# ScalarE takes all evictions of the transposed cross probabilities, the cross scores go ahead of the sums, and half of the router moves to the next step

### What does this kernel compute?

```python
# self attention: 16 heads of 64, soft cap 50, causal, gated
sim = 50 * tanh((q * 64 ** -0.5) @ k.T / 50); sim = where(causal, -max, sim)
out = softmax(sim) @ v * sigmoid(x @ w_gates)
x = layernorm(x + out @ w_out)
# cross attention to 77 context rows: 16 heads of 8
logits = (x @ wq + bq) @ (ctx @ wk + bk).T / sqrt(8) + mask * -1e9
x = layernorm(x + softmax(logits) @ (ctx @ wv + bv) @ wo + bo)
# mixture of 8 experts of width 512, the best one for each token
probs = softmax(x @ Wr); e = argmax(probs)
x = layernorm(x + max(probs) * (gelu(x @ W1[e] + b1[e]) @ W2[e] + b2[e]))
```

### What does the change do?

1. ScalarE, not VectorE, copies the second half (`g` = 2, 3) of the transposed cross probabilities out of PSUM, behind its tanh and exponentials of the first two head groups and ahead of its copies of q and k. TensorE's transpose of `xrec8` waits for these copies, before and after.
2. TensorE computes the cross scores ahead of the sums of the self attention's probabilities, and VectorE masks all four groups of cross scores ahead of the reciprocal of those sums.
3. For the seven groups of four batches the router's second part (`place`, the positions, the row ends and the router's exponential) runs one step later, between other work, and its logits lie in another bank. The last two groups stay as they were.
4. The table of the first 20 expert tiles is no longer computed in one piece at the end of step 30 but in three: at the end of step 30, in the middle of step 31, and at its end. Rows are sent by a slightly different plan.

```diff
+LATE = 7
+def router_at(g):
+    return (6, 2 * P) if g < LATE else (5, 0)
...
-        count = min(waiting - sent, 1 if n < B - 2 else 2)
+        count = min(waiting - sent, 1 if n < B - 1 else 2)
         ready = sent + count
-        if n - 2 in GROUP_OF:
+        if n < B and n - 3 in GROUP_OF:
+            waiting = n - 2
+        elif n >= B:
             waiting = n - 1
-        plan[n] = (sent, ready, waiting if n >= B else ready)
+        plan[n] = (sent, ready, waiting if n >= B - 1 else ready)
...
 # ScalarE
                     exped(0)
                     exped(1)
+                if has(n, 2, B + 1):
+                    for g in (2, 3):
+                        at_least(act, xpT_ready, 4 * r + g + 1)
+                        nc.scalar.copy(xprobsT[:, 4 * g:4 * g + 4, :],
+                                       ps[0:S2, 2 + g, :].rearrange("p (h i) -> p h i", h=4)).then_inc(xpT_b_kept, 1)
+                if n < B and n - 3 in GROUP_OF:
+                    exped_router(n - 3)
                 keep_qk(0)
                 keep_qk(1)
...
-                if r in GROUP_OF:
-                    g, first, size = GROUP_OF[r]
-                    act.wait_ge(one_hot_done, g + 1)
-                    nc.scalar.activation(r_exp[:, 0:size, :], r_low[:, 0:size, :], ACT.Exp).then_inc(r_exp_done, 1)
+                if n >= B and r in GROUP_OF:
+                    exped_router(r)
...
 # VectorE
-                if has_r:
-                    for g in (2, 3):
-                        at_least(dve, xpT_ready, 4 * r + g + 1)
-                        dve.tensor_copy(xprobsT[:, 4 * g:4 * g + 4, :],
-                                        ps[0:S2, 2 + g, :].rearrange("p (h i) -> p h i", h=4)).then_inc(xpT_b_kept, 1)
...
                     dve.tensor_copy(xrecT[:], ps[:, 5, P:2 * P]).then_inc(xrecT_kept, 1)
+                if n < B and n - 3 in GROUP_OF:
+                    positions(n - 3)
+                if n == B - 1:
+                    first_table()
+                if has_r:
                     dve.wait_ge(xrecT_kept, r + 1)
...
                     dve.tensor_copy(x1T[:], ps[:, 4, 0:P]).then_inc(x1T_kept, 1)
+                if n < B and n - 3 in GROUP_OF:
+                    row_ends(n - 3)
...
+                if has_x:
+                    masked(0)
+                    masked(1)
+                    masked(2)
+                    masked(3)
                 if has_s:
                     over_sums()
                     with_gates()
-                if has_x:
-                    masked(0)
-                    masked(1)
                 if has_r:
...
-                if has_x:
-                    masked(2)
-                    masked(3)
...
+                if n == B - 2:
+                    first_counts()
+                if n == B - 1:
+                    first_done()
+                if n >= B and r in GROUP_OF:
+                    positions(r)
...
-                if n == B - 2:
-                    first_table()
...
 # TensorE
+                def place(last):
+                    g, first, size = GROUP_OF[last]
+                    rb, r0 = router_at(g)
+                    pe.wait_ge(one_hot_done, g + 1)
+                    if g < LATE:
+                        at_least(pe, y_kept, n)
...
                 if has_s:
                     scores(2)
+                if n < B and n - 3 in GROUP_OF:
+                    place(n - 3)
...
                 project_qk(3)
-                if has_s:
-                    sum_probs()
                 if has_x:
                     at_least(pe, qkv1_kept, m + 1)
...
                 if has_s:
+                    sum_probs()
                     weigh(0)
                     weigh(1)
...
                     transpose_probs(0, m)
-                if r in GROUP_OF:
-                    pe.wait_ge(one_hot_done, g + 1)
...
+                if n >= B and r in GROUP_OF:
+                    place(r)
```

More of the change, by code:

```diff
@@ L644, in step, with exped_router @@
                     exped(1)
+                def exped_router(last):
+                    g, first, size = GROUP_OF[last]
+                    act.wait_ge(one_hot_done, g + 1)
+                    nc.scalar.activation(r_exp[:, 0:size, :], r_low[:, 0:size, :], ACT.Exp).then_inc(r_exp_done, 1)
+                if has(n, 2, B + 1):
[5 more added lines that the diff above has]
+                    exped_router(n - 3)
                 keep_qk(0)
@@ L815, in over_xsums, with positions, row_ends @@
                     dve.reciprocal(xrec[:], xsum[:]).then_inc(xrec_done, 1)
-                if has_r:
-                    for g in (2, 3):
-                        at_least(dve, xpT_ready, 4 * r + g + 1)
-                        dve.tensor_copy(xprobsT[:, 4 * g:4 * g + 4, :],
-                                        ps[0:S2, 2 + g, :].rearrange("p (h i) -> p h i", h=4)).then_inc(xpT_b_kept, 1)
+                def positions(last):
+                    g, first, size = GROUP_OF[last]
+                    rb, r0 = router_at(g)
+                    k = slice(first % ROWS, first % ROWS + size)
+                    dve.wait_ge(place_ready, g + 1)
+                    G.link(dve.tensor_tensor(r_at[:, 0:size, :],
+                                             ps[:, rb, r0 + P:r0 + P + size * NE].rearrange("p (b e) -> p b e", e=NE),
+                                             placed[:].unsqueeze(1).broadcast_to([P, size, NE]), ALU.add))
+                    dve.tensor_tensor(placed[:], ps[:, rb, r0 + P + 64:r0 + P + 64 + NE], placed[:],
+                                      ALU.add).then_inc(place_kept, 1)
+                    G.mark(dve.tensor_scalar(kept_rows[:, k, TOKEN], kept_rows[:, k, TOKEN], float(ROWS * P), None, ALU.add))
+                def row_ends(last):
+                    g, first, size = GROUP_OF[last]
+                    k = slice(first % ROWS, first % ROWS + size)
+                    dve.wait_ge(one_hot_done, g + 1)
+                    G.need()
+                    G.mark(dve.tensor_tensor(r_pos[:, 0:size, :], r_at[:, 0:size, :], one_hot[:, 0:size, :], ALU.mult))
+                    dve.wait_ge(r_exp_done, g + 1)
+                    G.mark(dve.tensor_reduce(r_sum[:, 0:size], r_exp[:, 0:size, :], AX.X, ALU.add))
+                    G.need()
+                    G.mark(dve.tensor_reduce(pos_f[:, 0:size], r_pos[:, 0:size, :], AX.X, ALU.add))
+                    G.mark(dve.reciprocal(kept_rows[:, k, PROB], r_sum[:, 0:size]))
+                    G.need()
+                    dve.tensor_copy(pos_i[:, k], pos_f[:, 0:size]).then_inc(row_done, 1)
+                    G.end()
                 if has_x:
@@ L903, in step @@
                     g, first, size = GROUP_OF[r]
-                    lg = ps[:, 5, 0:size * NE].rearrange("p (b e) -> p b e", e=NE)
+                    rb, r0 = router_at(g)
+                    lg = ps[:, rb, r0:r0 + size * NE].rearrange("p (b e) -> p b e", e=NE)
                     key = falling[:].unsqueeze(1).broadcast_to([P, size, NE])
@@ L947, in step @@
                     S.end()
[L949 to L961, removed]
+                if n >= B and r in GROUP_OF:
+                    row_ends(r)
                 if isinstance(n, int) and n == B:
@@ L992, in table, with first_counts @@
                     table_done, 1)
-            def first_table():
+            def first_counts():
                 dve.wait_ge(place_kept, groups_before(B - 4))
@@ L1002, in first_table, with first_done @@
                 T.mark(dve.tensor_scalar(jump[:], full[:], -float(P), float(REGION), ALU.mult, ALU.add))
-                T.link(dve.tensor_tensor_scan(full_end[:], ones[:, 0:NE], full[:], 0.0, ALU.mult, ALU.add))
+                T.mark(dve.tensor_tensor_scan(full_end[:], ones[:, 0:NE], full[:], 0.0, ALU.mult, ALU.add))
+            def first_table():
+                T.need()
                 table(full_end, None, 0, N_FULL)
+            def first_done():
                 T.link(dve.tensor_tensor(first_of[:], full_end[:], full[:], ALU.subtract))
@@ L1211, in sum_probs @@
                     at_least(pe, y_kept, n)
+                    at_least(pe, place_kept, groups_before(n - 2))
                     for g in range(4):
@@ L1261, in transpose_probs @@
                         last.then_inc(xpT_ready, 1)
+                def place(last):
+                    g, first, size = GROUP_OF[last]
+                    rb, r0 = router_at(g)
+                    pe.wait_ge(one_hot_done, g + 1)
+                    if g < LATE:
+                        at_least(pe, y_kept, n)
+                    marks = one_hot_b[:, :, :].rearrange("p b e -> p (b e)")
+                    mm(ps[:, rb, r0 + P:r0 + P + size * NE], before_b[:], marks[:, 0:size * NE], start=True, stop=(size == 1))
+                    for b in range(1, size):
+                        mm(ps[:, rb, r0 + P + b * NE:r0 + P + size * NE], ones_b[:], marks[:, 0:(size - b) * NE],
+                           start=False, stop=(b == size - 1))
```

(12 more changed lines are left out.)

### What does the profiler show before the change?

The page is one execution under the profiler, slowest core; times in us unless marked ns, Lnnn a source line. Parts: engine busy times, 40 slices in busy tenths (PEclk is TensorE's granted clock), DMA queues, the critical chain, the costliest instruction groups (busy, mean ns, idle before and its releaser), DMA issues.

```text
span 776.1 us, 21882 instructions
## 1 busy us (share of the span) xinstructions
PE 686.7 (88%) x8095; PEld 592.7 (76%) x8095; DVE 540.6 (70%) x1499; ACT 420.8 (54%) x865; POOL 263.7 (34%) x464
## 2 busy tenths in 40 slices
PE   4999899999999999999999999999999867777993
PEld 4777777777777777777777787778778656777993
DVE  2267777777777776777677767776777766846673
ACT  4666555565556555655565546564655443634551
POOL 5122221233323322333233333333333331464775
PEclk9999999999999999999999999999999988988997
DMA  8100000000000000000000000000000004353660
GB/s 225 47 7 14 7 14 8 17 12 17 11 18 11 18 11 17 11 18 11 16 13 17 11 11 18 17 12 11 17 11 11 19 1 117 101 170 104 182 170 18
DMA packets 34206, 29.77 MB, mean 38 GB/s; under 512 B 9529, under 2 KB 27689, under 8 KB 34104
## 3 DMA queue, kind: packets, MB, share of 16 engines
q1 hardware_dynamic: 26216, 13.89, 6.9%
q10 hardware_dynamic: 5616, 10.23, 4.6%
q0 software_dynamic: 2272, 4.27, 1.6%
HBM read 22.95 MB, written 5.87 MB: 37 GB/s over the span
## 4 chain that ended last, share of the span: by engine, by line
PE 65%; DVE 20%; issue 6%; ACT 4%; POOL 3%; DMA 1%; POOLq 0%; ACTq 0%; DVEq 0%
PE ps L1190 12%; PE ps L1154 10%; PE ps L1250 8%; PE ps L1260 7%; DVE logits L791 6%; PE ps L1286 4%; PE ps L1215 4%; PE ps L1205 4%; DVE rsum L774 4%; PE ps L1242 3%; PE ps L1091 3%; PE ps L1105 2%; ACT logits L668 2%; POOL out L479 1%; DVE logits L804 1%
## 5 line engine op out<-in xcount | busy, mean ns | idle before, releaser
L546 POOL COPY xrec<-xrec 128x128 f32<-128x128 f32 x32 | 9.2, 286 | 277.0 <-DVE xrec L815 277.0
L413 POOL TENSOR_SCALAR_AFFINE_SELECT probs<-probs 128x512 f32<-128x512 f32 x128 | 80.7, 653 | 54.6 <-ACT probs L625 54.6
L1190 PE MATMUL ps<-x_hi,w_hi 128*128 128x256 f32 x256 | 82.0, 320 | 10.0 <-DVE w_lo L1048 7.9
L619 ACT ACTIVATE probs<-ps 128x512 f32<-128x512 f32 x128 | 69.5, 595 | 37.8 <-PE ps L1154 37.4
L1260 PE MATMUL ps<-ident,logits 128*77 128x128 f32 x512 | 75.5, 295 | 12.7 <-ACT logits L668 11.6
L679 ACT COPY attnT<-ps 128x512 f32<-128x512 f32 x64 | 37.5, 586 | 82.3 <-PE ps L1228 80.0
L1260 PEld LDWEIGHTS ps<-ident,logits 128*77 128x77 f32 x512 | 61.2, 159 | 26.8 <-ACT gate_t L684 20.2
L1154 PE MATMUL ps<-qT,kT 64*128 64x128 f32 x1024 | 80.8, 302 | 0.9 <-ACT b1T L574 0.9
L1154 PEld LDWEIGHTS ps<-qT,kT 64*128 64x128 f32 x1024 | 67.8, 202 | 10.6 <-issue 8.7
L625 ACT ACTIVATE probs<-probs 128x512 f32<-128x512 f32 x128 | 73.8, 634 | 0.0
L1190 PE MATMUL ps<-x_hi,w_lo 128*128 128x256 f32 x256 | 73.7, 288 | 0.0
(11 more groups left out here) (184 smaller groups left out, 1615.7 us busy)
## 6 DMA issues: line engine op xcount, KB each, us to landing
w<-in_W ACTq DMA_DIRECT2D x39, 256.0 KB
trow<-scratch SPq DMA_DIRECT2D x39, 66.0 KB, 2.7
xT_sb<-in_xT SPq DMA_DIRECT2D x16, 128.0 KB, 2.1
x_sb<-in_x SPq DMA_DIRECT2D x32, 64.0 KB
w_sb<-in_W SPq DMA_DIRECT2D x4, 512.0 KB, 6.2
wqkv_sb<-in_w_qkv SPq DMA_DIRECT2D x3, 512.0 KB, 5.6
ctx_sb<-in_ctxT SPq DMA_DIRECT2D x32, 38.5 KB, 1.8
scratch<-nobody_row SPq DMA_DIRECT2D x8, 132.0 KB, 2.8
```

The lines of the kernel that those rows point to most:

```text
L413: return pool.affine_select(out=out_ap, in_=in_ap, pattern=pattern, compare_op=op, fill=fill, base=base, channel_multiplier=cm)
L619: nc.scalar.activation(probs[g][:], ps[:, g % 2, :].rearrange("p (h i) -> p h i", h=4), ACT.Tanh, scale=1.0 / (DH ** 0.5 * SOFTCAP)).then_ ...
L1190: last = mm(ps[:, bank, c * 2 * P:(c + 1) * 2 * P], ws[a][:, e:e + P], xs[b][pair][:], start=(t == 0), stop=(t == 2))
```

### How fast was the old version?

| What | Value |
|---|---|
| measured, median of 3 | 772.57 us |
| the profiled execution's own time | 777.84 us |
| span of its trace | 776.1 us |
| busy: PE, DVE, ACT, POOL | 88%, 70%, 54%, 34% |
| chain that ended last | PE 65%, DVE 20%, issue 6%, ACT 4% |
| a step with no router, 327.17 to 346.01 | 18.84 us, PE busy 17.62, clock 1.00 |
| the next, with the router's logits at its end, 346.01 to 365.02 | 19.01 us |
| the one behind it, 365.02 to 386.85 | 21.83 us, PE busy 19.57, clock 0.92 |
| stage 600 to 650, the end of self attention | PE busy 36.48 of 50 us, clock 0.87 |

### What did the forecast say?

The prediction took TensorE to bound the steps, so that any wait added to its fixed order is paid in full. Its terms, +25 - 3 - 18 + 1 = +5 us, gave 777.5 us, range 765 to 789.

### What happened to the run time?

Change in run time: +2.6%.

The changed kernel took 793.82 us (median of four runs, 792.73 to 795.53) beside 772.42 us for the kernel before (four runs): a ratio of 1.0258, with a 95% interval of 1.0218 to 1.0298 (the ratios are estimated over the runs, and are not exactly those of the medians). By the medians it is 21.4 us slower; 5 us were forecast.

The account below looks back on a forecast made before the run.

Parts of the forecast that it names:

- the end of self attention: Steps 30 and 31: the 4.97 us wait shrinks to about 2.1, step 30 gets one that size, rows scattered later: +1 us.
- The copies: ScalarE's copies end near 332.45, so the transpose of `xrec8` waits about 0.85 us more in each of 30 steps: +25 us.
- The fear that the clock might fall behind this wait: The 0.85 us wait stands near the 1.05 behind which the clock fell; this widens the upper side of the range.
- The new order of cross scores and sums: The 0.74 us wait ahead of the spreading goes, some 0.6 returns at the cross scores: 0.1 us saved per step, -3 us.
- The router's deferral: Behind the router's marks, TensorE's 1.05 us wait and slow matmuls go: seven groups at 2.6 us, -18 us.
- the forecast's other three terms: Reorder of cross scores and sums -3 us, router's deferral -18 us, end of self attention +1 us.
- The direction: Whole kernel: slower, by +5 us; chance of slower 0.59, within 0.2% 0.13, faster 0.28.
- the largest term: ScalarE's late copies ahead of the transpose of `xrec8`, in each of 30 steps: +25 us.

### Why was the prediction wrong?

**The main cause of the 21.4 us.** ScalarE's two copies of the transposed cross probabilities stand behind its two exponentials, and TensorE's fixed order has a transpose right there that waits for them. In the plain step that was read, that transpose starts 0.86 us later than before, and the step grows from 18.84 to 19.69 us; between 40 and 600 us TensorE waits there 27 times, 19.0 us in all. Three runs show it. With this part put into the kernel before by itself, the kernel took 793.32 us, 20.4 more than before. With the copies given back to VectorE and all else changed it took 771.22 us, 22.6 less than the 793.82 us of the whole change. With the copies still on ScalarE, but ahead of the exponentials, it took 767.78 us, 26.0 less. So what costs is the place in ScalarE's order and not its load. The Trainium skill, "PSUM — Partial Sum Buffer", section "Engine vs sequencer instructions", says that ScalarE's queue is strictly first in, first out. The trace agrees: the transposes that the copies read had ended at 333.13, as the exponentials began (333.11), and the copies began at 334.15.

**The step that failed: the end of self attention, forecast at +1 us.** The forecast took two waits of TensorE into account there: the one of 4.97 us in step 31 was to shrink to about 2.1, and one of that size was to come in step 30 where 0.78 stood. Both came, at 2.12 us. But it gave "the last rows are scattered a little later" no price of its own. The positions of the seventh group of batches come a step later, so the plan sends the last two batches' rows at the end of step 31, and the loads of all expert tiles wait for them. TensorE stands still for 8.33 us where it had no wait. With two rows sent a step earlier and all else changed, the wait was 0.37 us and the kernel took 788.73 us, 5.1 less; in its trace the stretch from the last deferred router's logits to the first tile is 49.90 us in place of 57.24 (the kernel before: 50.48). The forecast followed the table and the waits of the engines, but not the queue of rows through the plan of sends to the first load.

**The copies, forecast at +25 us: right.** The 0.85 us a step were read from the end of the exponentials at 331.4, the copies' 1.05 us and the transpose's old start at 331.63. The runs give 20 to 26 us. The fear that the clock might fall behind this wait did not come true: from 100 to 601 us the granted clock was 1.00.

**The new order of cross scores and sums, forecast at -3 us: right in kind, too large.** The prediction said that the 0.74 us wait ahead of the spreading would go and some 0.6 us come back ahead of the second cross score, as VectorE's copies of q, k and v and ScalarE's of the last projection end too late for it. The trace shows 0.38 us ahead of the cross scores and 0.29 us more within them. The step is 0.06 us shorter than with the old order, and with the old order put back alone the whole change took 791.98 us, 1.8 less: there is no gain to see.

**The router's deferral, forecast at -18 us: right in the traces, open in the timed runs.** The price of 2.6 us a group was read in one execution of 777.84 us, 5.4 above the median, in which the 16 score matmuls behind the router's marks took 1.96 us; at the full clock they take 1.16 (the 1.09 of the prediction is the distance to the next group's start). A period of four steps took 78.5 us in that execution and again in a second one, of 775.86 us, and 75.9 us with the deferral and the copies ahead of the exponentials: the 2.6 us. The timed runs keep less. The kernel with the copies ahead has all of the change but the copies' late place, so -20 us by the forecast's other three terms, and -12 to -15 with the 5 to 8 us that the late rows cost. It was 4.7 us faster than before by the medians and 8.4 by the ratio (3.6 to 13.3 by its interval). One reason may be the base. Thirteen runs of the kernel before on one chip spread from 767.80 us, at a mean granted clock of 0.978, to 778.92 us, at 0.961; the two traced executions were slower than the median, at 0.959 and 0.967. In how many places the clock falls in the faster ones is open.

**Two terms that are not independent.** With the copies late and nothing else changed, the clock stayed up behind five of the seven router's waits, and a period of four steps took 80.7 us in the mean. The deferral then has less left to save: 79.5 us with the old order of sums and scores, 79.2 with the new. So the copies cost 20 us in the kernel before and 26 us behind a deferral, and the deferral brings 2.6 us a group with the copies early and 1.2 with the copies late.

**The sum.** For a period of four steps the forecast was 3.4 us for the copies, less 0.4 for the order and 2.6 for the router: +0.4. Measured in the traces it is +0.7, from 78.5 to 79.2. So taken together the terms held in the long stage. In the traces the rest of the loss stands behind it: +6.8 us up to the first expert tile, where the forecast, with the seventh group's deferral in it, came to about nothing, and +1.6 in the expert tiles. The traces give 14.9 us; the timed runs give 21.4, as the traced execution of the kernel before was slower than its median by 5.4 us and the one of the changed kernel faster by 1.1. How much of the 5.4 us lies in what the forecast had priced in that execution is not shown. The direction and the largest term were right.

### What carries over to other kernels?

An eviction that is moved to an engine with idle time must be placed in that engine's order, not only in its load: here the same two copies cost 26 us behind two exponentials, and ahead of them TensorE's transpose waited for nothing in a plain step. Before a gain is priced from one trace, its own time should be set beside the median; where it is 5 us above, a second trace helps to tell which stage differs. Here two traces of the kernel before agreed in the stage that was priced, at 78.5 us a period, and differed in the expert tiles, 125.87 and 122.78 us. When work is deferred by a step, everything that is sent from it has to be followed to its last reader, here from the positions through the scatters to the first load of the next stage.

### What did the runs show of the hardware?

The granted clock after a wait of 1.05 us was not always the same. In two executions of the kernel before, the 16 score matmuls behind it took 1.69 to 1.98 us in all seven places. In the kernel before with ScalarE's copies alone they took 1.16 us (the level of 2.4 GHz) five times, with a granted clock of 1.00 in the 6 us from there, and 1.87 and 2.01 us twice, with 0.72, so partly at the level of 1.2 GHz. The waits of 0.70 us that the changed kernel has in each plain step, with matmuls in between, did not bring the clock down: it was 1.00 from 100 to 601 us.

A second place, which all kernels have once near 92 us, shows the same. Behind a wait of 1.06 us for `b1T` (0.91 us in the first trace of the kernel before, and 1.16 us behind it) the 16 score matmuls took 1.16 us in three traces: the second one of the kernel before, the copies back on VectorE and the copies ahead of the exponentials. They took 1.57 to 1.77 us in four: the whole change, the rows earlier, the old order and ScalarE's copies alone; in the whole change the granted clock from 92 to 96 us was 0.60. The four are those with the 0.70 us wait in their steps. That is a coincidence in one trace each; no run shows that it is the cause. At the router's marks it went the other way round.

The Trainium skill, "TensorE: Matmul & The Clock Gate", section "Part 1: The HAM clock gate", says that the point at which the clock changes is run-variable, since the monitor runs free of the kernel's start. The traces agree that the same wait is followed by either level; they do not show the reason.
